# Modulation rows in four column groups, gates from columns, and another order of the start-up of a fused adaLN transformer block

## What was changed

A modulation row was four matmuls that accumulate in two partitions of a bank. Now each of the four writes its own group of 32 output columns (partitions 32k to 32k+31, of which two hold values, from `sc_cols`, padded with zeros), all 128 partitions are copied, and the transposes that turned rows into columns become matmuls with `add_parts`, which add the four parts. The gates are worked out from such columns (`gate_cols`), turned back by one transpose, and stored as rows. The loads, and the work of every engine up to the second unit, stand in another order; the second batch's h1 is rounded by ScalarE from SBUF, and its rest is taken by GpSimd where VectorE took it. The bank of every later use moves by two.

```diff
+        sc_cols = sb("sc_cols", [P, DC, Q4], F32)
+        add_parts = sb("add_parts", [P, B], F32)
...
-            mod_rows = sb("mod_rows", [B, 2, D], F32, early)
+            mod_rows = sb("mod_rows", [P, 4, D], F32, early)
...
             sp.dma_start(cT[:, :, :], c_T).then_inc(cT_loaded, 16)
+            sp.dma_start(x_sb[:, 0], tiles(x_in, 0)).then_inc(x_loaded[0], 16)
             load_mod(0, wmod_a[:, 0])
-            sp.dma_start(x_sb[:, 0], tiles(x_in, 0)).then_inc(x_loaded[0], 16)
             load_mod(1, wmod_a[:, 1])
+            load_head(wqk_raw[:, :, :, :].rearrange("p k c n -> p (k c n)"), 0, 0, wqk_loaded, 2)
             sp.dma_start(x_sb[:, 1], tiles(x_in, 1)).then_inc(x_loaded[1], 16)
-            load_head(wqk_raw[:, :, :, :].rearrange("p k c n -> p (k c n)"), 0, 0, wqk_loaded, 2)
...
+            pool.wait_ge(lnT_done, DC * NG)
+            for g in range(NG):
+                for j in range(1, TPG):
+                    nc.gpsimd.memset(turned[g][:, :, TPG * g + j, 0:j, :], 0.0).then_inc(turned_zeroed, 1)
+            for g in range(NG):
+                for dc in range(DC):
+                    pool.wait_ge(h1_hi_done, DC * g + dc + 1)
+                    lo = h1_lo[:, dc, g * W:(g + 1) * W]
+                    nc.gpsimd.tensor_tensor(lo, lo.bitcast(F32), h1_hi[:, dc, g * W:(g + 1) * W].bitcast(F32),
+                                            ALU.subtract).then_inc(h1_lo_done, 1)
...
             def mod_row(n, vec, w):
...
                 for k in range(DC):
-                    last = mm(ps_x[n % 4][0:B, :], sc[:, k, :], w[:, k, :], start=(k == 0), stop=(k == DC - 1))
+                    last = mm(ps_x[n % 4][Q4 * k:Q4 * (k + 1), :], sc_cols[:, k, :], w[:, k, :], start=True, stop=True)
                 last.then_inc(bank_filled, 1)
...
-                        last = nc.tensor.transpose(ps_x[n % 4][:, at:at + B], mod_rows[:, k, dc * P:(dc + 1) * P],
-                                                   ident[0:B, 0:B])
+                        last = mm(ps_x[n % 4][:, at:at + B], mod_rows[:, first + k, dc * P:(dc + 1) * P], add_parts[:, :],
+                                  start=True, stop=True)
```

More of the change, by code:

```diff
@@ L194, in block_kernel @@
         ps_gu = [[S_BANKS[2 * c + k] for k in range(2)] for c in range(2)]
[L198 to L201, removed]
+        (ROW_0, ROW_1, COLS_01, ROW_GA, FIRST_Q0, ROW_GB, FIRST_Q1, COLS_G, FIRST_K1, FIRST_K0, GATES, V_0, ROW_3, V_1, V_2,
+         ROW_4, SECOND_K0, SECOND_Q1, V_3, SECOND_K1, COLS_34) = range(21)
+        FIRST_V = (V_0, V_1, V_2, V_3)
+        START_ROUND = {n: k for k, n in enumerate((FIRST_Q0, FIRST_Q1, FIRST_K1, FIRST_K0, V_0, V_1, V_2, SECOND_K0,
+                                                   SECOND_Q1, V_3, SECOND_K1))}
         PLACE = [{name: k for k, name in enumerate(names.split())} for names in (
@@ L225, in block_kernel @@
         BANKS_ALL = SLOT_32 + 10
-        assert BANKS_ALL % 4 == 0
+        ps_e = [ps_x[(BANKS_ALL + k) % 4] for k in range(4)]
         def score_pieces(i):
@@ L277, in block_kernel @@
         ln_lo = sem("ln_lo")
+        h1_hi_done = sem("h1_hi_done")
+        h1_lo_done = sem("h1_lo_done")
+        parts_ready = sem("parts_ready")
         h1_stored = sem("h1_stored")
@@ L402, in _ @@
             sp.dma_start(cT[:, :, :], c_T).then_inc(cT_loaded, 16)
+            sp.dma_start(x_sb[:, 0], tiles(x_in, 0)).then_inc(x_loaded[0], 16)
             load_mod(0, wmod_a[:, 0])
[L404 removed]
             load_mod(1, wmod_a[:, 1])
+            load_head(wqk_raw[:, :, :, :].rearrange("p k c n -> p (k c n)"), 0, 0, wqk_loaded, 2)
             sp.dma_start(x_sb[:, 1], tiles(x_in, 1)).then_inc(x_loaded[1], 16)
[L407 to L409 removed]
+            sp.dma_start(x_b1[:, 0], tiles(x_in, NG)).then_inc(x_loaded[NG], 16)
             load_wv(0, 0)
+            sp.dma_start(x_b1[:, 1], tiles(x_in, NG + 1)).then_inc(x_loaded[NG + 1], 16)
             load_mod(2, wmod_b[:, 0])
             load_mod(5, wmod_b[:, 1])
+            load_qk(1, 1)
             sp.dma_start(wr_raw[:, :, :], w_router).then_inc(small_loaded, 16)
@@ L415, in _, with store_h1 @@
             sp.dma_start(bsu[:, :, :], b_shared_up).then_inc(small_loaded, 16)
[L416 to L423, removed]
-            sp.wait_ge(bank_filled, ROW_GB + 1)
[L425 to L428, removed]
+            sp.wait_ge(bank_filled, ROW_GA + 1)
+            load_mod(3, wmod_b[:, 0])
+            sp.wait_ge(bank_filled, ROW_GB + 1)
+            load_mod(4, wmod_b[:, 1])
+            def store_h1(g):
+                sp.wait_ge(h1_lo_done, DC * (g + 1))
+                for part, h in enumerate((h1_hi, h1_lo)):
+                    sp.dma_start(h1_dram[part, :, :, g * W:(g + 1) * W], h[:, :, g * W:(g + 1) * W].bitcast(F32)) \
+                      .then_inc(h1_stored, 16)
+            store_h1(0)
+            sp.wait_ge(bank_emptied, GATES + 1)
+            sp.dma_start(rows_dram.rearrange("v b (c p) -> (v b c) p", p=P), gate_T[:, :]).then_inc(rows_stored, 16)
+            store_h1(1)
             sp.wait_ge(rows_stored, 16)
@@ L432, in _ @@
             load_wv(1, 2)
-            sp.wait_ge(h1_stored, 32)
+            load_qk(2, 2)
+            sp.wait_ge(bank_filled, ROW_4 + 1)
+            for g in range(NG):
+                sp.dma_start(acc[:, TPG * g:TPG * (g + 1), :], tiles(x_in, g)).then_inc(acc_loaded, 16)
+            sp.wait_ge(h1_stored, 16 * 2 * NG)
             slot(0)
@@ L771, in slot, with start_affine, start_hi @@
                 p_round(U, 1)
+            def start_affine(G, chunks):
+                cols = slice(G % NG * W, (G % NG + 1) * W)
+                for dc in chunks:
+                    affine(G, dc, S_BANKS[dc], 0, G // NG, None if G < NG else h1_lo[:, dc, cols].bitcast(F32))
+            def start_hi(G, chunks):
+                for dc in chunks:
+                    act.wait_ge(ln_affine, DC * G + dc + 1)
+                    cols = slice(G % NG * W, (G % NG + 1) * W)
+                    dst, src, done = (hT_hi[:, dc, cols], S_BANKS[dc], ln_hi) if G < NG else \
+                        (h1_hi[:, dc, cols], h1_lo[:, dc, cols].bitcast(F32), h1_hi_done)
+                    nc_act.activation(dst, src, ACT.Copy).then_inc(done, 1)
@@ L773, in _, with start_proj, start_v @@
+            def start_proj(n, k):
+                proj_round(n, k, ps_x[n % 4][:, :])
+            def start_v(k):
+                n = FIRST_V[k]
+                v_round(n, k, ps_x[n % 4][:, :], n + 1)
             layer_norm_sd(0)
             layer_norm_apply(0, x_sb[:, 0], x_sb[:, 0])
+            act.wait_ge(cols_ready, 1)
+            start_affine(0, (0, 1, 2))
+            start_hi(0, (0,))
             layer_norm_sd(1)
+            start_affine(0, (3,))
             layer_norm_apply(1, x_sb[:, 1], x_sb[:, 1])
-            act.wait_ge(cols_ready, 1)
@@ L778, in _ @@
[L778 to L787, removed]
@@ L788, in _ @@
-            proj_round(FIRST_Q0, Q0, ps_x[FIRST_Q0 % 4][:, :])
-            for i in (7, 6, 5, 4, 3, 2):
-                softmax_exp(0, 0, i)
-            v_round(FIRST_V, 0, ps_x[FIRST_V % 4][:, :], FIRST_V + 1)
+            start_hi(0, (2,))
+            start_affine(1, (0, 1, 2))
+            start_hi(1, (0, 2))
+            layer_norm_sd(2)
+            start_affine(1, (3,))
+            start_proj(FIRST_Q0, Q0)
+            layer_norm_apply(2, x_b1[:, 0], x_b1[:, 0])
+            layer_norm_sd(3)
@@ new lines, in _ @@
+            start_proj(FIRST_Q1, Q1)
+            start_affine(2, (0, 1, 2))
+            start_hi(2, (0, 1, 2))
+            start_affine(2, (3,))
+            layer_norm_apply(3, x_b1[:, 1], x_b1[:, 1])
+            start_hi(2, (3,))
+            start_proj(FIRST_K1, K1)
+            start_affine(3, (0,))
+            start_proj(FIRST_K0, K0)
+            start_hi(3, (0,))
+            start_affine(3, (1, 2))
+            start_hi(3, (1, 2))
+            start_v(0)
+            start_affine(3, (3,))
@@ L792, in _ @@
+            start_hi(3, (3,))
+            for i in (7, 6, 5):
+                softmax_exp(0, 0, i)
+            start_v(1)
+            softmax_exp(0, 0, 4)
+            start_v(2)
+            softmax_exp(0, 0, 3)
+            act.wait_ge(score_done, QT)
+            start_proj(SECOND_K0, K0)
+            start_proj(SECOND_Q1, Q1)
+            start_v(3)
+            softmax_exp(0, 0, 2)
+            start_proj(SECOND_K1, K1)
             softmax_exp(0, 0, 1)
             softmax_exp(0, 0, 0)
-            for k in range(1, 4):
-                v_round(FIRST_V + k, k, ps_x[(FIRST_V + k) % 4][:, :], FIRST_V + k + 1)
@@ L796, in _ @@
[L796 to L799, removed]
+            act.wait_ge(h1_stored, 16 * 2 * NG)
             p_round(0, 1)
@@ L930, in layer_norm_rstd, with split_in_order, rest_hi, rest_lo @@
                                        op0=ALU.mult, op1=ALU.mult).then_inc(ln_shift, 1)
+            def split_in_order(G):
+                return G if G < NG else G - NG
```

(179 more changed lines are left out.)

112 lines of the change are left out of this document (48 added, 64 removed).

## The program it belongs to

```python
mod = (silu(c) @ wmod).reshape(2, 6, 1, 512)          # c: (2, 512), wmod: (512, 3072)
sa, ca, ga, sb, cb, gb = (mod[:, k] for k in range(6))
ga = (2 * (ga >= 0) - 1) * maximum(abs(ga), 0.25)     # gb likewise
h = layernorm(x) * (1 + ca) + sa
x = x + ga * attention(h, W_K, W_Q, W_V, W_O)         # 16 heads of 128, causal, softmax(s / sqrt(128))
h = layernorm(x) * (1 + cb) + sb
x = x + gb * moe(h)                                   # 2 shared and 6 routed experts of 256
```

## Baseline

| What | Value |
|---|---|
| Median of 3 runs | 1748.9 us (1747.36 to 1753.68) |
| Profiled execution: its own time, its span | 1755.74 us, 1754.0 us |
| TensorE matmuls (PE) busy | 1695.2 us, 97% |
| VectorE (DVE) busy | 1070.5 us, 61% |
| ScalarE (ACT) busy | 668.6 us, 38% |
| GpSimd (POOL) busy | 765.5 us, 44% |
| Mean granted TensorE clock | 0.985 |

### Profiler output for the unedited kernel

One profiled execution on the slowest core, in us unless ns is written; L12 is line 12 of the kernel. 1 busy time (PEld: TensorE's weight loads), 2 busy tenths in 40 slices (PEclk: granted clock), 3 DMA queues, 4 the chain that ended last, 5 costly groups with the idle time before them and its releaser, 6 DMA issues.

```text
span 1754.0 us, 25843 instructions
## 1 busy us (share of the span) xinstructions
PE 1695.2 (97%) x8544; PEld 1427.9 (81%) x8544; DVE 1070.5 (61%) x1812; ACT 668.6 (38%) x1329; POOL 765.5 (44%) x549
## 2 busy tenths in 40 slices
PE   5899999999999998999999999998899999999998
PEld 2588888898888887888888888886567888888886
DVE  6866776767767767677776776776563333333335
ACT  4444444544444443554454444446421111111111
POOL 2156655655557554575555555737430220220200
PEclk8999999999999999999999999999989999999999
DMA  7544445444554656444544454446100110000002
GB/s 276 203 109 125 117 106 140 109 115 122 122 129 112 197 150 187 121 122 101 143 108 115 122 125 124 107 121 187 49 37 0 37 36 0 36 35 1 0 0 96
DMA packets 80626, 181.71 MB, mean 104 GB/s; under 512 B 18855, under 2 KB 18855, under 8 KB 79550
## 3 DMA queue, kind: packets, MB, share of 16 engines
q1 hardware_dynamic: 80574, 181.04, 37.9%
HBM read 69.81 MB, written 10.50 MB: 46 GB/s over the span
## 4 chain that ended last, share of the span: by engine, by line
PE 89%; DVE 5%; ACT 2%; issue 1%; POOL 1%; DMA 1%; SPq 1%; DVEq 0%; POOLq 0%; ACTq 0%
PE ps_x L1361 20%; PE ps_x L1363 20%; PE ps_x L1362 20%; PE ps_s L1430 11%; PE ps_s L1361 6%; PE ps_s L1363 6%; PE ps_s L1362 6%; DVE st L918 1%; DMA x_sb<-x_in 1%; POOL pT_lo L581 1%; SPq L384 1%; DVE acc L1017 1%; PE ps_x L1615 0%; DVE nmax L993 0%; DVE shift L929 0%
## 5 line engine op out<-in xcount | busy, mean ns | idle before, releaser
L581 POOL TENSOR_TENSOR pT_lo<-pT_lo,pT_hi 128x512 fp32r<-128x512 f32 (+2 forms) x320 | 367.8, 1184 | 306.0 <-ACT pT_hi L729 306.0
L723 ACT ACTIVATE probs<-ps_s,nmax 128x1024 f32<-128x1024 f32 (+7 forms) x256 | 189.6, 741 | 352.8 <-DVE nmax L993 348.3
L1361 PE MATMUL ps_x<-hT_hi,wqk_hi 128*128 128x512 f32 x512 | 201.2, 393 | 7.1 <-DVE hT_lo L940 5.4
L1003 DVE STREAM_TRANSPOSE turned<-probs 128x1024 f32<-128x1024 f32 (+7 forms) x256 | 191.5, 762 | 20.1 <-ACT probs L723 18.3
L1362 PE MATMUL ps_x<-hT_lo,wqk_hi 128*128 128x512 f32 x512 | 200.2, 391 | 0.0
L1363 PE MATMUL ps_x<-hT_hi,wqk_lo 128*128 128x512 f32 x512 | 200.2, 391 | 0.0
L993 DVE TENSOR_REDUCE nmax<-ps_s 128x1 f32<-128x1024 f32 (+7 forms) x256 | 194.0, 758 | 8.7
L1017 DVE SCALAR_TENSOR_TENSOR acc<-ps_x,rinv,acc 128x512 f32<-128x512 f32 x256 | 177.5, 735 | 0.4 <-PE ps_x L1363 0.4
L729 ACT ACTIVATE pT_hi<-pT_lo 128x512 fp32r<-128x512 f32 (+2 forms) x320 | 159.7, 578 | 39.2 <-DMA pT_lo<-turned 39.1
L1184 DVE SCALAR_TENSOR_TENSOR hid<-ps_s,bgu,hid 128x512 f32<-128x512 f32 x48 | 36.0, 750 | 223.2 <-PE ps_s L1363 223.2
L543 POOL TENSOR_TENSOR w_gd_hi<-wf_land,ones 128x2048 fp32r<-128x2048 f32 x7 | 25.2, 3600 | 313.3 <-PE ps_x L1363 313.2
(11 more groups left out here) (171 smaller groups left out, 4019.1 us busy)
## 6 DMA issues: line engine op xcount, KB each, us to landing
pT_lo<-turned SPq DMA_DIRECT2D x512, 128.0 KB, 2.3
pT_lo<-turned SPq DMA_DIRECT2D x512, 64.0 KB, 2.0
wqk_raw<-w_attn SPq DMA_DIRECT2D x32, 512.0 KB, 3.7
wf_land<-w_routed SPq DMA_DIRECT2D x6, 1538.0 KB
wv_raw<-w_attn SPq DMA_DIRECT2D x16, 512.0 KB, 4.7
wo_raw<-w_attn SPq DMA_DIRECT2D x32, 256.0 KB, 3.2
wmod_a<-w_mod SPq DMA_DIRECT2D x4, 1024.0 KB, 10.7
acc<-x_in SPq DMA_DIRECT2D x4, 1024.0 KB, 9.0
```

Of the source, the lines that this page charges most:

```text
L581: nc.gpsimd.tensor_tensor(p_part(pT_lo, g, part), p_part(pT_lo, g, part).bitcast(F32), p_part(pT_hi, g, part).bitcast(F32), ALU.subtract). ...
L723: nc_act.activation(probs_tile(i).rearrange("p (a n) -> p a n", n=n), score_tile(i), ACT.Exp, bias=nmax[:, i:i + 1], accum_out=rsum[:, par ...
L1003: v.transpose(turned[g][:, :, 0:i + 1, i % TPG, :].rearrange("p c j i -> p j c i"), probs_tile(i).rearrange("p (j c k) -> p j c k", c=4, k ...
L1361: mm(out, stat[0], mov[0], start=first, stop=False)
```

## A guess before measuring

The start, its first hundred microseconds, was to decide the change, through TensorE's idle time and modulation rows. Gains of about 10 (rows), 4 (x tile) and 3 us (projections), less 3, made about 14: 1735 us, range 1723 to 1746.

## Measured

About level: a run takes 0.32% less time than it did.

The changed kernel takes 1748.3 us (median of 12 runs, 1742.31 to 1750.58) against 1751.55 us for the kernel before (12 runs, 1747.36 to 1755.81). The ratio is 0.9968, with a 95% interval of 0.9953 to 0.9984: a gain of about 5.6 us by the ratio (0.0032 of 1751.55), 3.3 us by the two medians; both lie in the interval, 2.8 to 8.2 us. The forecast was 1735 us, some 14 us faster. The profiled execution took 1742.31 us, with a span of 1740.5 us; it is the fastest of the 12, so the 13.5 us between the two profiled spans must not be read as the gain.

A forecast was written before the change was run, and what follows sets the result against it.

The forecast's parts named there:

- forecast gain of about 14 us: Whole kernel: the start's gains less about 3 us given back, giving 1735 us; chance of faster 0.75.
- the 4 us of the earlier x tile: Start: asking for the x tile ahead of the modulation weights brings it about 4 us earlier.
- Writing a row's products into four column groups: Four modulation rows among the scores: 14 us become 3.5, about 10 gained; zero if groups run one after another.
- The 12.1 us load that began the chain: Start of the kernel: taken to be the load of the first x tile, 12.1 us long.
- Projections fill the gaps between the layer norms: Start, where TensorE was busy 17.3 of 30 us between 20 and 50 us: another 3 us or so gained.
- The gate work runs beside a busy TensorE: Gate work with its 3.34 us reciprocal shrinks to small operations on all partitions; counted as no gain.
- The denser hand-overs and GpSimd's added subtractions: GpSimd takes over eight subtractions and hand-overs become denser: perhaps 3 us lost.
- the way to be slower that was named: Column groups give nothing and TensorE waits on GpSimd's later splits: about 1755 us; chance of slower 0.04.
- The gain of the start reaches the end unchanged: From 130 us TensorE is always busy and only PSUM banks rotate, so the start's gain or loss carries through.

## Looking back

### Why the prediction was wrong

The main cause: the change took the expected work off TensorE, but the new order put the scaling of the first output weights third on VectorE's list of unit 0, ahead of the rest of a values bank that TensorE was waiting on, and that scaling needs a gate row that makes a trip to DRAM and back. TensorE stood still for 6.6 us and ran at a granted clock of 0.71 in the ten microseconds from 70 us. With that one call moved behind the copy of the last modulation row, the kernel took 1740.17 us, 0.9928 of the kernel before (12.6 us of gain), where the change as made gave 0.9968 and 0.9962 in two timings (5.6 and 6.7 us). Up to the first softmax row of the third attention unit, the landmark by which the start is measured here, TensorE was busy for 108.6 us and idle for 26.3 before the change, 99.9 and 27.5 after it, and 100.2 and 21.5 with the call moved. So the shortfall is idle time that was to fall and did not. The forecast gain of about 14 us is close to the 12.6 us measured with the call moved; as the 4 us of the earlier x tile came to 0.6, part of that closeness is luck.

Point by point:

- *Writing a row's products into four column groups makes a row about a quarter as long, worth about 10 us.* Right in its mechanism. At the full clock a row is 1.06 us, and 3.62 us with the groups taken out. With the groups taken out and the new order kept, the third unit begins at 135.9 us instead of 127.4 and the kernel takes 1755.15 us, a ratio of 1.001. The Trainium skill, page TensorEngine Tiling (Array Packing), section Theoretical Speedup, gives up to 4 times where one dimension is at most 32; the trace, with 32 stationary columns, agrees, with 3.4 times. That the total comes out near 10 us is partly luck: the sum counted four rows and left out the two that come first (9.9 us together before, 3.9 after), and it put the way from rows to columns at nothing, which went from 1.3 to 6.0 us, since a set of 16 of the matmuls that add the parts took 1.84 us at the full clock and a set of the old transposes 0.62.
- *The x tile is asked for ahead of the modulation weights, worth 4 us.* Wrong, by a misread row. The 12.1 us load that began the chain was the second x tile, not the first; it landed at 14.96 us before and at 16.29 us after, since the change puts the projection weights ahead of it. The first tile landed at 6.82 us instead of 9.56, but nothing on TensorE's list came sooner for it, since the modulation rows stand first there and now waited 9.7 us for their weights. With the old order of loads put back, the third unit began at 128.0 us instead of 127.4: the term was 4 us and measured 0.6, little more than the 0.4 by which two traces of the same kernel differ there.
- *Projections fill the gaps between the layer norms, worth 3 us.* Right locally, between 20 and 50 us: TensorE was busy for 22.9 us there instead of 17.3. But over the first 130 us its idle time went from 26.3 to 27.5 us, since a new hole opened later.
- *The gate work runs beside a busy TensorE, so count nothing for it.* This step failed. It looked at the arithmetic alone, which did shrink (a 3.34 us reciprocal on two partitions became 0.20 us). The result still has to be stored, spread and loaded before the output weights can be scaled, 7.85 and 7.59 us in the chain, the store behind 2 MB and the loads behind another 2 MB of the second batch's normalised tokens on their way to DRAM; before the change the consumer stood so late on VectorE's list that this cost nothing, and after it stood ahead of work that TensorE needed.
- *The denser hand-overs and GpSimd's added subtractions give 3 us back.* Under-sized, and put on another engine: TensorE waited for GpSimd nowhere in the first 140 us, so neither half of the way to be slower that was named (groups that give nothing, waits for GpSimd's splits) came about. The new wait was the 6.6 us for VectorE, and the low clock came on top; moving the scaling out of the way brought the third unit 5.7 us forward. The Trainium skill, page TensorE: Matmul & The Clock Gate, section HAM oscillation — how this bites in real kernels, describes a clock that drops when matmuls wait on transfers; the trace agrees, with 0.71 at 70 to 80 us, right behind the hole, and 1.00 in that stretch with the hole taken out.
- *The gain of the start reaches the end unchanged.* Right: from the third unit to the last one it is 1035.0 us before and 1034.8 us after. That the two profiled spans lie 13.5 us apart is the start (7.5 us) and a shorter tail in that trace (behind the last unit's first softmax row, 578.4 us instead of 584.0); the same kernel in a second trace had the start again (127.0 us) and a tail 4.9 us longer.

### What to carry to other kernels

When work on an in-order engine is moved earlier, look up what it waits for, not only how long it takes: an operation of 0.7 us whose input comes by way of DRAM held up VectorE for 8.9 us and TensorE for 6.6. Shortening the arithmetic of a value does not make the value early, if a store and a load stand behind it; follow each moved consumer back through its transfers. And measure a gain at a landmark that both traces share, such as the start of the third unit, before comparing whole spans.

### What was not expected of the hardware

The part behind the last unit's first softmax row, where the code is the same but for its banks, took 578.0 to 584.9 us in the seven traces. Of this, 53.3 to 61.0 us lie around the routing, from ScalarE's selection step to the first activation of a routed expert, 117.7 to 122.3 us lie ahead of that, and the 405.1 us behind it are the same in all seven, within 0.1 us. Around TensorE's idle time at the routing the clock stayed low for longer or shorter: 0.62 and 0.52 over the twenty microseconds from 1300 us in the kernel before, 0.83 and then 1.00 over the twenty from 1290 us in the first trace of the changed one. The spread is as large as the gain in question, so a single profile cannot carry a difference of half a per cent in this kernel.

A tiny VectorE operation was slow beside GpSimd: `shift` (128x4) took 1.66 us at 23.09 us, while GpSimd ran a subtraction of two tiles from 22.40 to 24.74 us, and the same operation took 0.16 us at 43.19 us, with GpSimd idle. These are the changed kernel's instructions, VectorE's and then GpSimd's:

```profile
23.09 1.66 DVE L1002 SCALAR_TENSOR_TENSOR shift<-mv,rstd 128x4 f32<-128x4 f32 x1
...
43.19 0.16 DVE L1002 SCALAR_TENSOR_TENSOR shift<-mv,rstd 128x4 f32<-128x4 f32 x1
```

```profile
22.40 2.34 POOL L585 TENSOR_TENSOR wv_lo<-wv_raw,wv_hi 128x1024 fp32r<-128x1024 f32 x1
```

The slow one ended at 24.75 us, with the subtraction. It was not the only one: in the starts of six of the seven traces, nine VectorE operations of this kind (with a scalar operand, on 4 or 8 columns) began while a GpSimd subtraction, copy or memset was running, took 0.46 to 3.51 us, and ended within 0.03 us of the GpSimd instruction. Reciprocals of the same size begun in such stretches took 0.16 to 0.18 us. In the run with the scaling moved later, `shift` came after GpSimd's work and took 0.16 us, and the addition of one to the scale columns was held instead, for 1.86 us from 20.42 us, while GpSimd worked from 20.36 to 22.25 us. No run took the GpSimd work away, so the cause is not isolated; `shift` lies on the chain that leads to the second tile's normalised rows.
